# An S5 block on one core: prologue and first turn rescheduled on all engines

## The diff under test

The order of calls is changed in the lists of all four engines, up to the first turns of the loop. On TensorE the calls of `warm` after the norms of chunk 1 go from 4 and 6 matmuls to 4, the diagonal skips and the state inputs of chunks 1 and 2 move, and the transposes of chunk 2 go ahead of the first feed-forward. On VectorE the low part of W1 is one instruction instead of four and stands behind the first `w`; statistics of chunk 2 are spread between the states of chunk 0. On ScalarE the condition's tables of the second norm come first, and the norms of chunks 1 and 2 stand ahead of the splits of W1 and b2. On GpSimd the skip of chunk 2 no longer waits for `w` of chunk 1, that of chunk 3 stands ahead of the second norm's powers of chunk 2, and in the loop `shift_x` and `rstd_of` change places.

```diff
@@ -326,9 +326,11 @@
                 pool.tensor_tensor(carry[:, :, :], carry_part[:, :, :], carry_part2[:, :, :], ALU.add) \
                     .then_inc(carry_ready, 1)
 
-            def second_modulation():
+            def second_scale():
                 pool.wait_ge(ff_tables_ready, 1)
                 pool.tensor_tensor(scale2[:, :], scale_c[:, :], scale_ff[:, :], ALU.mult).then_inc(modulation2_ready, 1)
+
+            def second_shift():
                 pool.tensor_tensor(shift2a[:, :], shift_c[:, :], scale_ff[:, :], ALU.mult).then_inc(table_chain, 1)
                 pool.wait_ge(table_chain, 1)
                 pool.tensor_tensor(shift2[:, :], shift_ff[:, :], shift2a[:, :], ALU.add).then_inc(modulation2_ready, 1)
@@ -372,31 +374,34 @@
             pool.memset(ones_r[:, :].bitcast(F32), 1.0)
             pool.memset(b2_split[:, :].bitcast(F32), 0.0).then_inc(ones_r_ready, 1)
             carry_matrices()
+            second_scale()
             rstd_of(0, 1)
-            second_modulation()
+            second_shift()
+            rstd_of(0, 2)
             rstd_of(1, 0)
             pool.wait_ge(w_ready, 1)
             skip_tables()
-            rstd_of(0, 2)
-            rstd_of(0, 3)
-            rstd_of(1, 1)
-            pool.wait_ge(w_ready, 2)
             shift_x(2)
             scale_skip(2)
             add_skip(2)
+            rstd_of(1, 1)
+            rstd_of(0, 3)
+            pool.wait_ge(w_ready, 2)
+            shift_x(3)
+            scale_skip(3)
+            add_skip(3)
             rstd_of(1, 2)
             rstd_of(0, 4)
-            shift_x(3)
             for i in range(1, NC):
-                if i + 2 < NC:
+                if i >= 2 and i + 2 < NC:
                     scale_skip(i + 2)
                     add_skip(i + 2)
                 if i + 1 < NC:
                     shift_w(i + 1)
+                if i + 3 < NC:
+                    shift_x(i + 3)
                 if i + 4 < NC:
                     rstd_of(0, i + 4)
-                if i + 3 < NC:
-                    shift_x(i + 3)
                 if i + 2 < NC:
                     rstd_of(1, i + 2)
 
@@ -550,11 +555,9 @@
             link(dve.tensor_scalar(b_bar_part[:, 1, :], b_swapped[:, :], w_im[0:R, 1:2], None, ALU.mult))
             dve.scalar_tensor_tensor(b_bar[:, 1, :], b_parts[:, :], w_re[0:R, 1:2], b_bar_part[:, 1, :],
                                      ALU.mult, ALU.subtract).then_inc(b_bar_ready, 1)
-            def low_w1(f):
-                tile = slice(f * D, (f + 1) * D)
-                if f == 0:
-                    dve.wait_ge(w1_hi_ready, 1)
-                dve.tensor_tensor(w1_lo[:, tile], w1_sb[:, tile], w1_hi[:, tile].bitcast(F32), ALU.subtract) \
+            def low_w1():
+                dve.wait_ge(w1_hi_ready, 1)
+                dve.tensor_tensor(w1_lo[:, :], w1_sb[:, :], w1_hi[:, :].bitcast(F32), ALU.subtract) \
                    .then_inc(w1_split, 1)
 
             def split_b2():
@@ -667,21 +670,22 @@
             raw1(1)
             mean1(1)
             state(0, 0)
+            raw_stats_of(0, 2, [0, 1])
             state(0, 1)
-            for f in range(NF):
-                low_w1(f)
+            raw_stats_of(0, 2, [2, 3])
+            mean1(2)
             gate_state(0)
             add_state(0)
             raw2(0)
             mean2(0)
+            scale_input(1)
             scale_early_w(0)
-            scale_input(1)
             shift_early_w(0)
             state(1, 0)
-            raw1(2)
+            low_w1()
+            scale_input(2)
             state(1, 1)
             low_v(0)
-            mean1(2)
             raw1(3)
             mean1(3)
             split_b2()
@@ -689,10 +693,9 @@
             add_state(1)
             raw2(1)
             mean2(1)
+            state(2, 0)
             scale_early_w(1)
-            scale_input(2)
             shift_early_w(1)
-            state(2, 0)
             state(2, 1)
             low_v(1)
             gate_state(2)
@@ -783,38 +786,38 @@
             nc.scalar.copy(gate_a[:, :], p_h[0][:, 0:D])
             nc.scalar.copy(shift_ff[:, :], p_h[0][:, D:2 * D])
             nc.scalar.copy(d_rows[:, :], p_h[0][:, 2 * D:3 * D]).then_inc(gate_a_ready, 1)
-            act.wait_ge(bT_in_psum, 1)
-            nc.scalar.copy(bT_odd[:, 1, :], p_t2[:, even]).then_inc(bT_ready, 1)
-            nc.scalar.copy(bT[:, :], p_t2[:, 0:2 * R]).then_inc(bT_ready, 1)
-            act.wait_ge(cT_zeroed, 1)
-            act.wait_ge(cT_in_psum, 1)
-            nc.scalar.activation(cT_pair[even, 0:D], p_y[0][even, 0:D], ACT.Identity, scale=c_sign[even, :])
-            act.wait_ge(shift_state_in_psum, 1)
-            nc.scalar.copy(shift_state[:, :], p_h[0][:, 0:NB]).then_inc(shift_state_ready, 1)
-            nc.scalar.activation(cT_pair[odd, D:2 * D], p_y[0][odd, 0:D], ACT.Identity, scale=c_sign[odd, :])
-            nc.scalar.copy(b1_col[:, :], p_y[0][:, D:D + NF]).then_inc(cT_ready, 1)
             act.wait_ge(mod_c_in_psum, 1)
             nc.scalar.activation(scale_ff[:, :], p_h[1][:, 0:D], ACT.Identity, bias=1.0)
             nc.scalar.activation(scale_c[:, :], p_h[1][:, 2 * D:3 * D], ACT.Identity, bias=1.0)
             nc.scalar.copy(shift_c[:, :], p_h[1][:, 3 * D:4 * D]).then_inc(ff_tables_ready, 1)
-            act.wait_ge(w1_landed, 16)
-            nc.scalar.copy(w1_hi[:, :], w1_sb[:, :]).then_inc(w1_hi_ready, 1)
+            act.wait_ge(bT_in_psum, 1)
+            nc.scalar.copy(bT_odd[:, 1, :], p_t2[:, even]).then_inc(bT_ready, 1)
+            nc.scalar.copy(bT[:, :], p_t2[:, 0:2 * R]).then_inc(bT_ready, 1)
+            act.wait_ge(shift_state_in_psum, 1)
+            nc.scalar.copy(shift_state[:, :], p_h[0][:, 0:NB]).then_inc(shift_state_ready, 1)
+            act.wait_ge(cT_zeroed, 1)
+            act.wait_ge(cT_in_psum, 1)
+            nc.scalar.activation(cT_pair[even, 0:D], p_y[0][even, 0:D], ACT.Identity, scale=c_sign[even, :])
+            nc.scalar.activation(cT_pair[odd, D:2 * D], p_y[0][odd, 0:D], ACT.Identity, scale=c_sign[odd, :])
+            nc.scalar.copy(b1_col[:, :], p_y[0][:, D:D + NF]).then_inc(cT_ready, 1)
             nc.scalar.copy(gate_ff[:, :], p_h[1][:, D:2 * D]).then_inc(gate_ff_ready, 1)
+            norm1(1)
             act.wait_ge(mod_a_in_psum, 1)
             nc.scalar.copy(shift1[:, :], p_y[1][:, 0:D])
             nc.scalar.activation(scale1[:, :], p_y[1][:, D:2 * D], ACT.Identity, bias=1.0).then_inc(skip_parts_ready, 1)
+            norm1(2)
+            act.wait_ge(w1_landed, 16)
+            nc.scalar.copy(w1_hi[:, :], w1_sb[:, :]).then_inc(w1_hi_ready, 1)
             act.wait_ge(b2_landed, 32)
             nc.scalar.copy(b2_hi[0:1, :], b2_rows[0:1, :])
             nc.scalar.copy(b2_hi[32:33, :], b2_rows[32:33, :]).then_inc(b2_hi_ready, 1)
-            norm1(1)
             high_v(0)
             gelu(0, 0)
             gelu(1, 0)
-            norm1(2)
             gelu(2, 0)
             gelu(3, 0)
+            high_v(1)
             norm1(3)
-            high_v(1)
             for i in range(1, NC):
                 gelu(0, i)
                 if i + 1 < NC:
@@ -922,7 +925,7 @@
                 if f == 0:
                     pe.wait_ge(v_hi_ready, c + 1)
                     if c == 0:
-                        pe.wait_ge(w1_split, NF)
+                        pe.wait_ge(w1_split, 1)
                 hi, lo = v_hi[:, c % RING, :], v_lo[:, c % RING, :]
                 if NF * c + f >= 2:
                     pe.wait_ge(h_ready, NF * c + f - 1)
@@ -1005,43 +1008,40 @@
                 pe.wait_ge(b_bar_ready, k + 1)
                 last = turn(p_t2[:, k * R:(k + 1) * R], b_bar[:, k, :], R)
             last.then_inc(bT_in_psum, 1)
-            pe.wait_ge(uT_ready, 1)
-            early_skip(0, [0])
             pe.wait_ge(bT_ready, 2)
             pe.wait_ge(gate_a_ready, 1)
             pe.matmul(p_h[0][:, 0:NB], bT[:, :], shift1T[:, :], start=True, stop=False)
             pe.matmul(p_h[0][:, 0:NB], bT_odd[:, :, :].rearrange("d k p -> d (k p)"), shift1T[:, :], start=False,
                       stop=True).then_inc(shift_state_in_psum, 1)
             state_inputs(0)
-            early_skip(0, [1])
+            early_skip(0, [0])
             state_carried(0)
-            early_skip(0, [2, 3])
+            early_skip(0, [1, 2, 3])
             state_outputs(0)
             modulation(p_y[1][:, 0:2 * D], 0, 2 * D, bm_landed).then_inc(mod_a_in_psum, 1)
             turn_n(1)
+            early_skip_shift(1)
             warm(p_y[0], 4)
-            early_skip_shift(1)
-            warm(p_y[0], 6)
             state_inputs(1)
+            turn_n(2)
+            early_skip(1, range(STEPS))
             turn_w(0)
             state_carried(1)
-            early_skip(1, range(STEPS))
 
             hidden(0, 0)
             state_outputs(1)
             hidden(1, 0)
+            state_inputs(2)
             ff_bias(0)
             feed_forward(0, 0)
-            feed_forward(1, 0)
```

(9 more changed lines are left out.)

## What the kernel has to compute

```python
mod = t @ Wm + bm
shift_a, scale_a, gate_a, shift_ff, scale_ff, gate_ff = split(mod, 6)
y_mod = ln(y) * (1 + scale_a) + shift_a
a_y = s5(y_mod, Lam, B, C, D_diag, log_step)   # xs[l] = Lam_bar * xs[l-1] + B_bar @ u[l]; 2 Re(C xs) + D u
y = y + gate_a * a_y
scale_c, shift_c = split(t @ Wc + bc, 2)
y_norm = ln(y) * (1 + scale_c) + shift_c
y_mod = y_norm * (1 + scale_ff) + shift_ff
h = gelu(y_mod @ W1 + b1)
return y + gate_ff * (h @ W2 + b2)
```

## Where the time went without the edit

| | before |
|---|---|
| median of three runs | 117.62 us |
| profiled execution | 117.5 us, span 115.8 us |
| TensorE matmul busy | 101.5 us (88%) |
| VectorE busy | 77.7 us (67%) |
| ScalarE busy | 55.5 us (48%) |
| GpSimd busy | 68.0 us (59%) |

### Profiler output for the unedited kernel

The page is one execution under the profiler, slowest core; times in us unless marked ns, Lnnn a source line. Parts: engine busy times, 40 slices in busy tenths (PEclk is TensorE's granted clock), DMA queues, the critical chain, the costliest instruction groups (busy, mean ns, idle before and its releaser), DMA issues.

```text
span 115.8 us, 2043 instructions
## 1 busy us (share of the span) xinstructions
PE 101.5 (88%) x656; PEld 88.0 (76%) x656; DVE 77.7 (67%) x304; ACT 55.5 (48%) x123; POOL 68.0 (59%) x122
## 2 busy tenths in 40 slices
PE   4998879499998994596998999999999999699970
PEld 4882567299886982584996889899998988688860
DVE  5489987970999469968766898695596478207032
ACT  0513954800366621844278629538665453663220
POOL 3848469152195754899997997999739705220000
PEclk9999999959999999999999999999999999999998
DMA  1669840000000000020020002002000200200202
GB/s 49 185 192 279 278 178 0 6 3 0 0 0 0 0 6 3 16 78 0 0 91 0 6 0 91 0 0 91 6 0 0 91 3 0 91 6 0 91 0 91
DMA packets 4660, 5.57 MB, mean 48 GB/s; under 512 B 1189, under 2 KB 2473, under 8 KB 4650
## 3 DMA queue, kind: packets, MB, share of 16 engines
q1 hardware_dynamic: 4168, 5.25, 13.7%
q10 hardware_dynamic: 290, 0.20, 0.6%
q0 software_dynamic: 192, 0.01, 0.1%
HBM read 3.35 MB, written 2.10 MB: 47 GB/s over the span
## 4 chain that ended last, share of the span: by engine, by line
PE 54%; DVE 19%; POOL 10%; ACT 7%; DMA 3%; issue 3%; SPq 2%; DVEq 0%; ACTq 0%; POOLq 0%
PE p_y L967 18%; PE p_c L904 5%; DVE raw_stats L429 4%; PE p_h L937 4%; PE p_h L933 4%; PE p_h L934 4%; PE p_t L833 4%; DMA x_sb<-in_x_dram 3%; PE p_y L837 3%; POOL rstd L273 3%; ACT n L752 3%; PE p_b L882 2%; PE p_b L883 2%; POOL x_shifted L288 2%; PE p_b L867 2%
## 5 line engine op out<-in xcount | busy, mean ns | idle before, releaser
L766 ACT ACTIVATE h<-p_h,b_col 128x512 f32<-128x512 f32 x32 | 21.9, 685 | 31.6 <-PE p_h L937 31.6
L967 PE MATMUL p_y<-w_sb,h 128*128 128x128 f32 x240 | 32.2, 278 | 1.6 <-ACT h L766 1.5
L967 PEld LDWEIGHTS p_y<-w_sb,h 128*128 128x128 f32 x240 | 29.1, 192 | 2.9 <-ACT h L766 2.8
L273 POOL TENSOR_TENSOR rstd<-var_eps,minus_half 128x4 f32<-128x4 f32 x16 | 16.8, 1049 | 0.2
L933 PE MATMUL p_h<-v_hi,w_lo 128*128 128x512 f32 x32 | 14.7, 458 | 0.0
L267 POOL TENSOR_SCALAR var_eps<-mean_var 128x4 f32<-128x4 f32 x16 | 3.9, 244 | 17.8 <-DVE mean_var L436 17.1
L742 ACT ACTIVATE n<-x_sb,norm_bias,rstd 128x128 f32<-128x128 f32 x32 | 13.1, 483 | 0.6 <-POOL norm_bias L278 0.6
L937 PE MATMUL p_h<-v_lo,w_hi 128*128 128x512 f32 x32 | 12.6, 395 | 0.0
L934 PE MATMUL p_h<-v_hi,w_hi 128*128 128x512 f32 x32 | 12.6, 394 | 0.0
L752 ACT ACTIVATE n<-y,norm_bias,rstd 128x128 f32<-128x128 f32 x24 | 9.8, 481 | 3.6 <-POOL norm_bias L278 3.6
L340 POOL TENSOR_TENSOR w<-w_part,shift 128x512 f32<-128x512 f32 x6 | 7.6, 1271 | 5.5 <-DVE w_part L603 5.5
(11 more groups left out here) (216 smaller groups left out, 204.0 us busy)
## 6 DMA issues: line engine op xcount, KB each, us to landing
x_sb<-in_x_dram SPq DMA_DIRECT2D x8, 256.0 KB, 5.7
out_dram<-y SPq DMA_DIRECT2D x7, 256.0 KB, 2.0
w_sb<-in_L_cond_W_dram SPq DMA_DIRECT2D x2, 256.0 KB, 4.5
wmod<-in_L_cond_Wm_dram SPq DMA_DIRECT2D x1, 256.0 KB, 3.8
out_dram<-y SPq DMA_DIRECT2D x2, 128.0 KB, 1.8
wmod<-in_L_cond_Wm_dram ACTq DMA_DIRECT2D x1, 128.0 KB, 2.3
wmod<-in_L_cond_Wc_dram SPq DMA_DIRECT2D x1, 128.0 KB, 3.0
cond_sb<-in_cond_dram ACTq DMA_DIRECT2D x1, 64.0 KB, 1.9
```

What stands on the lines that cost most here:

```text
L273: pool.tensor_tensor(rstd[k][:, c, :], var_eps[k][:, c, :], minus_half[:, :], ALU.pow) \
L766: nc.scalar.activation(h[:, c % 2, f, :], p_h[f % 2][:, :], ACT.Gelu_apprx_tanh, bias=b1_col[:, f:f + 1]).then_inc(h_ready, 1)
L967: ins = pe.matmul(ff_bank[:, j * D:(j + 1) * D], h[:, c % 2, f, j * NB:(j + 1) * NB], w2_sb[:, f, :], start=False, stop=(f == NF - 1 and j ...
```

## Expected

Two stretches before 62 us decide, as TensorE then works without a gap to about 96 us. Gains of 2.5 + 4 us, less about half a microsecond, make about 6 us: 111.6 us, between 108.8 and 115.2.

## Measured

| | before | after |
|---|---|---|
| median | 117.07 us (4 runs, 116.52 to 118.38) | 111.28 us (4 runs, 111.27 to 111.89) |
| profiled execution | 117.5 us, span 115.8 us | 111.28 us, span 109.5 us |
| TensorE matmul busy | 101.5 us | 99.0 us |

What follows compares the result with a forecast made beforehand.

Steps and rivals of the forecast that it cites:

- The first low half of v near 28.3 us: First stretch, chunk 0: with norm 1 earlier, v's low half comes near 28.3 us instead of 30.9, worth 2.5 us.
- TensorE, which had filled the time with twenty passes of dummies, can take the transposes of w at once: First stretch on TensorE: transposes of w follow the first w, near 25.1 us, where before they waited until 28.8 us.
- The clock: A lower clock, with new waits for states, gives back about half a microsecond; before already shows one at 23 to 26 us.
- 3.5 to 4 us: Second stretch, 44 to 56 us: GpSimd's skips in its idle time remove most of TensorE's some 4 us wait for chunk 2's w.
- About half a microsecond given back to new waits: Deduction from the 2.5 + 4 us gain: about half a microsecond lost to new waits for states and a lower clock.
- On the other side: the clock stays at half from 20 to 34 us: Counter-case: few dummies, TensorE's work there, 11.6 us less 2.9 of dummies, doubles; about 119.5 us; chance of slower 0.04.
- the first term: First stretch: earlier norms of chunk 1 and transposes of w of chunk 0 bring v's low half forward, 2.5 us.
- the second: Second stretch, 44 to 56 us: GpSimd's skips moved into idle time, 3.5 to 4 us, entered in the sum as 4.

## Looking back

### Why the prediction was right in the total, and where its steps failed

The forecast was 111.6 us, from 2.5 us of an earlier first turn, 4 us from GpSimd's skips, and half a microsecond given back. Measured were 111.28 us, 5.5 us under the kernel before at a ratio of 0.9533. The main cause is two moves, one after the other on the path: ScalarE's norms of chunks 1 and 2 ahead of tables and splits, and GpSimd's skips of chunks 2 and 3 ahead of the work that waits. With both undone, and every other part of the change left in, the kernel took 117.09 us, a ratio of 0.9989 to before (0.9925 to 1.0052).

- "The first low half of v near 28.3 us": the mechanism held, the size was too small. `v_lo`, this low half, ended for chunk 0 at 27.72 us, 3.2 us earlier than before, and 3.7 us when the traces are laid on the end of the prologue. With only the norms put back behind the tables and splits the kernel took 114.51 us, 3.2 us more; with the clock held, 1.7 us more.
- "TensorE, which had filled the time with twenty passes of dummies, can take the transposes of w at once": dropping the dummies was not what freed them. In the changed kernel, putting the dummies back gave 111.35 us and taking all out gave 111.28 us, the change's own time. They delayed the transposes by 0.8 us in the trace, which a shorter copy on VectorE took up again. The wait for the late norm held the transposes longer: with four dummies, norms and skips late and the clock at 1.00 they began 13.2 us after the start of the input scaling of chunk 0, the mark on which the traces are laid, against 14.1 us before and 10.5 us in the change.
- The clock was put on the wrong side. It was counted as something given back; in fact the profile of before shows half the clock at 23 to 26 us, behind a stretch where TensorE stood mostly idle for the norm (0.38 us busy from 20 to 22 us), and the change has 0.994 to 1.000 in all runs. Runs of the kernel before at 0.994 to 0.999 took 116.5 us and the others, at 0.981 to 0.985, 117.3 us or more, so 5.2 us of the gain stand without the clock. With late norms, filling TensorE's wait for them with dummies took the time from 114.51 to 112.97 us and the clock from 0.982 to 0.985 up to 0.998 to 1.000. But the wait is not shown to be the cause: in the one profile without the filling half the clock lay at 16 to 19 us, ahead of the wait, and with norms and skips both late the same wait, not filled, left the clock at 1.00 in the profile.
- "3.5 to 4 us" for the skips: `w` of chunk 2 did come too late, but most of the idle time counted for it was another wait. The 1.6 and 1.4 us in the two windows from 44 to 52 us were in the main waits for VectorE's states of chunk 3 (1.61 and 1.20 us); TensorE waited for `w` of chunk 2 for 1.06 us. In the change 0.52 and 1.20 us of the first two remain, and the third is gone. With GpSimd's skips alone put back, the 1.06 us returned, VectorE waited 0.83 us for the skip of chunk 2, and the time rose by 2.0 us to 113.28 us.
- "About half a microsecond given back to new waits" missed the wait that mattered. GpSimd's multiply for the skip of chunk 2 now runs while VectorE copies one row of b2 ahead of the gate of chunk 1, and that copy took 1.30 us instead of 0.18 us. The new hole of TensorE at 32 to 34 us, 1.40 us for a state of chunk 2, lies behind the same chain; with the dummies put back the copy took 0.27 us and the hole was 0.36 us.
- "On the other side: the clock stays at half from 20 to 34 us" did not come: without any dummies the granted clock of the profile was 1.00 throughout. Its sum was off as well: 11.6 less 2.9 us doubled, on top of the forecast, gives 120.3 us and not 119.5 us, and TensorE was busy for 12.27 us in that stretch.

The total came out well partly by luck: the first term was too small and the second too large.

### What to carry to other kernels

Move first what the bounding engine waits for: two reordered producers were worth all of this change, and the dummies that stood in front of the late consumer cost no time when they were put back (111.35 us). Before an idle time is put down to one late producer, read the releaser of each wait in it: of some 4 us only 1.06 us belonged to the producer that was moved. When a block of work is moved into GpSimd's idle time, look at what VectorE does in that very microsecond: here a copy went from 0.18 to 1.30 us. And read the granted clock of each run beside its time, as one kernel took 116.5 us at 0.994 to 0.999 and 117.3 us or more at 0.981 to 0.985.

### What the runs showed of the hardware

A VectorE copy of one row of 128 elements took 0.18 us beside an idle GpSimd, 0.18 us within a GpSimd power of 128x4 that ran for 1.03 us, and 1.30 us when it started 0.06 us behind a GpSimd multiply of 128x512. The profiles differed by 0.5 us at the end of the prologue (14.66 to 15.24 us for the same instruction), also between kernels that are the same up to there, which is as much as some parts of the change are worth, so traces were laid on that mark. The three profiles with the mark at 15.24 us had a slower TensorE in the prologue: two of its passes of 128x128 took 0.80 us near 7 us, against 0.49 us in the others, while the windows print a granted clock of 1.00 for both. Dropping the dummies, so that TensorE stood idle 0.7 us more ahead of the state inputs of chunk 1, left the clock at 1.00, while before, with a wait of 1.62 us and then single transposes only, half the clock followed. A wait of 2.29 us left it at 1.00 in one profile, and one list of TensorE's instructions up to 19 us ran at half the clock from 16 us on in one profile and at full clock in another.
